# Gated delta, inversion: where the last third's 16-row stages stand, and a 32-row product replaced by transposes

## The chip, the core and the metric

One core of a Trainium2 chip runs the whole program. The metric is the device time of an execution in microseconds (us). Before the change, three timed runs gave a median of 1490.49 us (1485.39 to 1509.91). TensorE is PE in the profile, VectorE DVE, ScalarE ACT, GpSimd POOL and SyncE SP.

## The reference, cut to what matters

The program is a stack of eight layers on 1024 tokens of 256 features: attention, a gated feed-forward layer with ternary weights, gated delta, and others. The change lies in gated delta alone, six heads over 1024 tokens, with keys of 32 and values of 64 numbers:

```python
def _step(S, xs):
    qt, kt, vt, gt, bt = xs
    S = S * jnp.exp(gt)[..., None, None]
    pred = jnp.einsum('bhk,bhkv->bhv', kt, S)
    delta = (vt - pred) * bt[..., None]
    S = S + jnp.einsum('bhk,bhv->bhkv', kt, delta)
    return (S, jnp.einsum('bhk,bhkv->bhv', qt, S))
```

The kernel doesn't step token by token. It takes 128 tokens at a time, and within them every `delta` depends on the earlier ones, which is a triangular system. Its matrix, one plus a strictly triangular 128x128 matrix A, has to be inverted for each of 6 heads x 8 pieces of 128 tokens, 48 in all. The inverse T is kept transposed.

## The kernel before

`gated_delta` runs in blocks of code with a barrier between them. The block that matters builds T for the 48 matrices. It treats them in three thirds of `CB` = 16 matrices (b = 0, 1, 2; heads 0 and 1, 2 and 3, 4 and 5).

- Blocks of 16 rows on the diagonal are inverted on DVE by substitution (`substitute`), first for thirds 0 and 1 together, then, beside PE's work on those, for third 2.
- From 16 to 32 rows: `x16(b)` multiplies A by T, ACT keeps the result (`keep_x16`), `y16(b)` multiplies by T again, DVE adds it (`add_y16`). Each is 64 products of 32x32 tiles with 16 columns. `turn_rows` on DVE then makes the transposed blocks.
- From 32 to 64 rows: `x32(b)` (32 products), ACT's `keep_x32`, and `y32(b)`. y32 makes the new off-diagonal blocks. It has 16 products (L1648) for one block as it is, `T64[group(1), :, group(0)]`, put in place by `join_first` out of PSUM, and 32 products (L1652) for two blocks transposed, `TT[group(q), :, group(q + 1)]`, put in place by `join`. A group is 32 partitions.
- From 64 to 128 rows: `x64(b)`, `keep_x64`, `y64(b)`, each 16 products of 64x64 tiles, and a copy of the result to `TT`. For the last third these come in two halves of 8 products (`x64_last`, `y64_last`).
- `w_features(f, half)` multiplies T by the keys: f = 0 for thirds 0 and 1, f = 1 for third 2. The block of code ends with it.

Every fp32 product stands in the trace as two matmuls and two weight loads. `keep_busy(pe, bank, n)` issues n products of 128x128 by 128x512 whose results nobody reads. There are no transfers in this block.

The order on each engine is the order in which the code of the engine issues. Each engine takes its instructions in order, and one that waits for a semaphore holds those behind it. PE goes through x16, y16, x32 and y32 of thirds 0 and 1, with keep-busy products behind each, and then through the rest of all three thirds without any. Semaphores of the change: `joined[b]` counts the two copies of `join(b)`, `joined_first` the calls of `join_first`, `t32_done` those of `add_y16`; `x64_waits(b)` waits for the first two.

## Time and profile before

| | |
|---|---|
| median of the timed runs | 1490.49 us |
| the timed runs | 1485.39, 1490.49, 1509.91 us |
| the profiled execution | 1484.38 us |
| its span, first to last instruction | 1482.7 us |
| mean granted clock of TensorE | 0.945 |
| PE busy | 1353.4 us, 91% of the span |
| DVE busy | 891.5 us, 60% |
| ACT busy | 696.5 us, 47% |
| instruction packets of the queue q8 | 108, 1.77 MB |

The shares are means over the whole program. The inversion's block of code begins about 425 us after the span's start and ends about 495 us after it. A row of the timeline merges instructions that follow each other on one line of the kernel: its start, its length from the first start to the last end, the count, and in brackets how long the engine was idle ahead of it and what it waited for ("issue": nothing that the profile shows). The granted clock of PE is 1.00 at 2.4 GHz and 0.50 at 1.2 GHz.

### The profile page before, as it was taken

Reading aid. Unit: us, or ns where it says so; the run is one execution under the profiler, and the core shown is the slowest. Engines: PE = TensorE matmul, PEld = TensorE weight load, DVE = VectorE, ACT = ScalarE, POOL = GpSimd, SP = SyncE. Lnnn points to the kernel's source line nnn. Section 1 sums busy time; section 2 is a strip of 40 time slices with the busy share of each in tenths; the row PEclk is TensorE's granted clock in tenths of the full one; section 3 lists DMA queues with packets and bytes.
Section 4 is the critical chain, followed back from the end, with each engine's and each line's share of the span. In section 5 each row is a group of like instructions: output and inputs, shape, how many; then the busy total and the mean of one; then the engine's idle time right before and its main releaser. Section 6 shows DMA issues by size and latency. Waiting matters only on the chain. (4 is left out here: it accounts for less than half of the span.)

```text
span 1482.7 us, 32896 instructions
## 1 busy us (share of the span) xinstructions
PE 1353.4 (91%) x13705; PEld 749.8 (51%) x13705; DVE 891.5 (60%) x2142; ACT 696.5 (47%) x1042; POOL 277.6 (19%) x343
## 2 busy tenths in 40 slices
PE   7999997988679988989999989988699999989989
PEld 3355554464347773644555464445245555564436
DVE  3899994647484456649999555323455555526331
ACT  5577786636463226446777732102344444442110
POOL 4331431001510000043000001101433433200210
PEclk9999998999888989999999989999699999999999
DMA  3223301000300000032221030002100000000000
GB/s 88 66 35 68 68 3 32 2 2 0 114 2 4 16 1 15 1 61 34 37 42 24 3 104 0 0 9 48 20 12 17 15 13 15 7 1 1 1 0 29
DMA packets 33958, 37.48 MB, mean 25 GB/s; under 512 B 9153, under 2 KB 24626, under 8 KB 33810
## 3 DMA queue, kind: packets, MB, share of 16 engines
q1 hardware_dynamic: 33810, 35.39, 10.8%
q8 instruction: 108, 1.77, 0.5%
q14 instruction: 40, 0.33, 0.1%
HBM read 18.43 MB, written 1.07 MB: 13 GB/s over the span
## 5 line engine op out<-in xcount | busy, mean ns | idle before, releaser
L586 DVE TENSOR_REDUCE row_max_pieces<-psum 128x1 f32<-128x512 f32 (+3 forms) x672 | 407.0, 646 | 122.7 <-PE psum L481 120.4
L685 ACT ACTIVATE probs<-psum 128x1024 f32<-128x1024 f32 (+7 forms) x384 | 343.8, 900 | 219.7 <-PE psum L481 219.3
L535 PE MATMUL psum<-probs,v_ones 128*32 128x256 f32 (+1 forms) x2688 | 239.1, 376 | 8.6 <-POOL probs L470 4.2
L481 PE MATMUL psum<-q_all,k_head 97*32 97x512 f32 (+3 forms) x1536 | 193.8, 497 | 3.5 <-issue 3.5
L481 PE MATMUL psum<-k_stack,q_stack 96*32 96x512 bf16 x2048 | 162.7, 387 | 5.3 <-DVE row_max_pieces L586 3.1
L481 PE MATMUL psum<-q_stack,k_stack 97*32 97x512 bf16 x2048 | 160.8, 385 | 0.0
L535 PEld LDWEIGHTS psum<-probs,v_ones 128*32 128x32 f32 x2688 | 88.4, 109 | 85.3 <-POOL probs L470 20.9
L481 PE MATMUL psum<-k_head_bf,q_all_bf 80*32 80x512 bf16 (+3 forms) x768 | 95.3, 342 | 5.6 <-POOL q_all_bf L2511 3.7
L481 PEld LDWEIGHTS psum<-q_all,k_head 97*32 97x32 f32 x1536 | 79.2, 110 | 35.0 <-issue 9.3
L481 PEld LDWEIGHTS psum<-k_stack,q_stack 96*32 96x32 bf16 x2048 | 58.1, 97 | 72.1 <-DVE row_max_pieces L586 20.4
L481 PEld LDWEIGHTS psum<-q_stack,k_stack 97*32 97x32 bf16 x2048 | 59.2, 97 | 50.8 <-ACT probs L685 3.7
L2103 PE MATMUL psum<-lora_in,arena 128*128 128x512 f32 (+1 forms) x192 | 80.0, 595 | 3.4 <-DVE lora_in L2181 3.4
L2135 ACT ACTIVATE silu<-psum 128x512 f32<-128x512 f32 x44 | 26.3, 597 | 118.6 <-PE psum L2103 118.6
L2193 DVE TENSOR_TENSOR gate_weighted<-psum,weight_rows 128x512 f32<-128x512 f32 (+1 forms) x48 | 33.1, 690 | 78.6 <-PE psum L2103 78.5
L2053 PE MATMUL psum<-xn_features,arena 128*128 128x512 f32 (+1 forms) x192 | 79.4, 594 | 0.0
L481 PEld LDWEIGHTS psum<-k_head_bf,q_all_bf 80*32 80x32 bf16 x768 | 37.3, 97 | 52.1 <-issue 24.5
L318 PE MATMUL psum<-xn_parts,w_up_signs 128*128 128x512 bf16 x192 | 49.2, 394 | 10.5 <-DVE xn_parts L367 10.5
L470 POOL TENSOR_SCALAR_AFFINE_SELECT probs<-probs 128x128 f32<-128x128 f32 x128 | 36.9, 293 | 114.5 <-ACT probs L685 114.5
L2115 POOL TENSOR_TENSOR mixed_hidden<-slot_hidden 128x512 f32<-128x512 f32 x22 | 27.8, 1265 | 160.0 <-DVE slot_hidden L2198 160.0
L2103 PEld LDWEIGHTS psum<-lora_in,arena 128*128 128x128 f32 (+1 forms) x192 | 32.2, 181 | 46.8 <-issue 39.8
L2053 PEld LDWEIGHTS psum<-xn_features,arena 128*128 128x128 f32 (+1 forms) x192 | 32.4, 181 | 42.3 <-issue 40.7
L2508 POOL TENSOR_TENSOR q_all<-by_cos_over_by_sin,by_sin_moved 64x512 f32<-64x512 f32 x32 | 40.7, 1270 | 65.2 <-DVE row_max_pieces L586 39.5
(358 smaller groups left out, 2079.7 us busy)
## 6 DMA issues: line engine op xcount, KB each, us to landing
q_stack<-arena SPq DMA_DIRECT2D x32, 96.0 KB, 2.6
k_stack<-arena SPq DMA_DIRECT2D x32, 96.0 KB, 2.6
arena<-gd_g_sums SPq DMA_DIRECT2D x6, 512.0 KB, 6.1
q_stack<-arena SPq DMA_DIRECT2D x32, 64.0 KB, 2.3
k_stack<-arena SPq DMA_DIRECT2D x32, 64.0 KB, 2.3
x_tokens<-in_x SPq DMA_DIRECT2D x4, 256.0 KB, 3.4
k_stack<-arena SPq DMA_DIRECT2D x32, 32.0 KB, 2.3
q_stack<-arena SPq DMA_DIRECT2D x32, 32.0 KB, 2.1
```

The source lines that it names most:

```text
L318: last = pe.matmul(psum[:, 2 * b + j, :], w[:, k, e * P:(e + 1) * P], XP[:, part, k, cols(half)], start=(part == 0 and k == 0), stop=(part ...
L470: pool.affine_select(out=own, in_=own, compare_op=ALU.is_ge, fill=0.0, base=0, pattern=[[1, P]], channel_multiplier=-1).then_inc(masked, 1)
L481: last = pe.matmul(o[j:j + 32], by[:, j:j + 32], rows, **flags)
L535: last = pe.matmul(psum[32 * g:32 * g + VW, PVB, a - g * D:D], V[:, c, h, :], pr[:, n % PB, a:(g + 1) * D], start=(c == 0), stop=(c == (2 ...
L586: last = dve.reduce_max(mx[:, h % 2, qt, i:i + 1], o[:, 0:plain], AX.X)
L685: act.activation(pr[:, n % PB, q_from(c):], psum[:, 2 * (n % 2):2 * (n % 2) + 2, :].rearrange("p a n -> p (a n)")[:, q_from(c):], ACT.Exp, ...
L2053: pe.matmul(psum[rows, 2 * (p % BUF) + j, :], w[wb][:, kk, features], XNT[:, kk, cols], start=(kk == 0), stop=False, skip_group_check=True)
L2103: last = pe.matmul(psum[rows, 2 * (p % BUF) + j, :], w[wl][:, features], Z[:, j, k, cols], start=False, stop=True, skip_group_check=True)
L2115: pool.tensor_tensor(MX[:, f, cols], H[:, 0, f, cols], H[:, 1, f, cols], ALU.add).then_inc(mixed, 1)
L2135: act.activation(sil[:, i % 2, :], psum[:, 2 * (p % BUF), :], ACT.Silu).then_inc(silu, 1)
L2193: last = dve.tensor_tensor(gc[rows, i % 2, :], psum[rows, 2 * (p % BUF) + 1, :], CB[rows, k, cols], ALU.mult)
L2508: pool.tensor_tensor(Q[0:RD, h % QSLOTS, cols(half)], t[0:RD, i % 3, :], moved[:, i % 3, :], ALU.add).then_inc(added, 1)
```

## The change

One of the three products of y32 goes. The block that `join_first` put in place is the transpose of one that `join` puts in place, so `join_first` becomes a transpose on DVE, which waits for `joined[b]`. On PE, x16(2) and y16(2) move up, among the y32 stages of thirds 0 and 1, each with two keep-busy products behind it. x32(2) and y32(2) each move up one place. Both halves of `x64_last` come ahead of `w_features(0, ...)`, both halves of `y64_last` behind it. On ACT, `keep_x16(2)` comes ahead of the joins, and the copies of third 2 move up. On DVE, `add_y16(2)` and `turn_rows(1)` now stand behind a `join_first` each, and the copy of the first y64, which ACT did, comes to DVE.

```diff
@@ -1591,8 +1591,10 @@
                     for q in range(4):
                         copy(TT[group(q), blk(b), group(q)], MA[n][group(q), s:s + CB, :], **kw).then_inc(columns_placed, 1)
 
-                def join_first(copy, b, **kw):
-                    copy(T64[group(1), blk(b), group(0)], bank(b, 0)[group(1)], **kw).then_inc(joined_first, 1)
+                def join_first(dve, b):
+
+                    dve.wait_ge(joined[b], 1)
+                    dve.transpose(T64[group(1), blk(b), group(0)], TT[group(0), blk(b), group(1)]).then_inc(joined_first, 1)
 
                 def join(copy, b, **kw):
                     for q in (0, 2):
@@ -1645,9 +1647,6 @@
                             pe.wait_ge(x_kept, 2 * (b + 1))
                             pe.wait_ge(t_turned[slot_of(b * CB)[0]], 3)
                             for i, c in enumerate(chunks(b)):
-                                pe.matmul(bank(b, 0)[group(1), i], t_columns(1, c), X32[group(1), b, i],
-                                          start=True, stop=True)
-                            for i, c in enumerate(chunks(b)):
                                 for q in (1, 3):
                                     last = pe.matmul(bank(b, 1)[group(q - 1), i], X32[group(q), b, i],
                                                      t_columns(q, c), start=True, stop=True)
@@ -1691,37 +1690,45 @@
 
                         pe.wait_ge(swept[0], T16)
                         keep_busy(pe, 6, kept_busy)
-                        for stage in (x16, y16, x32, y32):
+                        for stage in (x16, y16):
                             for b in range(2):
                                 stage(b)
-                                keep_busy(pe, 6, 2 if stage in (x16, y16) else 1)
+                                keep_busy(pe, 6, 2)
+                        for b in range(2):
+                            x32(b)
+                            keep_busy(pe, 6, 1)
                         x16(2)
+                        keep_busy(pe, 6, 2)
+                        y32(0)
+                        keep_busy(pe, 6, 1)
+                        y16(2)
+                        keep_busy(pe, 6, 2)
+                        y32(1)
+                        keep_busy(pe, 6, 1)
                         x64_waits(0)
                         for i in range(CB):
                             x64(0, i)
-                        y16(2)
+                        x32(2)
                         x64_waits(1)
                         y64_waits(0)
                         for i in range(CB):
                             x64(1, i)
                             y64(0, i)
-                        x32(2)
+                        y32(2)
                         y64_waits(1)
                         for i in range(CB):
                             y64(1, i)
-                        y32(2)
+                        x64_waits(2)
+                        pe.wait_ge(joined[2], 2)
+                        for half in range(2):
+                            for i in range(CB // 2):
+                                x64_last(half, i)
                         w_features(0, 0)
                         w_features(0, 1)
-                        x64_waits(2)
-                        for i in range(CB // 2):
-                            x64_last(0, i)
-                        y64_waits(2)
-                        for i in range(CB // 2):
-                            x64_last(1, i)
-                            y64_last(0, i)
-                        y64_waits(3)
-                        for i in range(CB // 2):
-                            y64_last(1, i)
+                        for half in range(2):
+                            y64_waits(2 + half)
+                            for i in range(CB // 2):
+                                y64_last(half, i)
                         for half in range(NH2):
                             w_features(1, half)
                         keep_busy(pe, 0, kept_busy // 2)
@@ -1756,27 +1763,21 @@
                             act.wait_ge(t32_done, b + 1)
                             place_rows(act.activation, b, **copy)
                             keep_x32(b)
+                        keep_x16(act, 2)
                         for b in range(2):
                             act.wait_ge(y_in, b + 1)
-                            join_first(act.activation, b, **copy)
                             join(act.activation, b, **copy)
-                        keep_x16(act, 2)
-                        keep_x64(0)
-                        keep_x64(1)
-                        act.wait_ge(y64_in, 1)
-                        act.activation(TT[lo, blk(0), hi], half_bank(0)[lo], ACT.Copy).then_inc(y64_kept[0], 1)
                         act.wait_ge(t32_done, 3)
                         place_rows(act.activation, 2, **copy)
+                        keep_x64(0)
                         keep_x32(2)
-                        act.wait_ge(y_in, 3)
-                        join_first(act.activation, 2, **copy)
-                        keep_w(0, 0)
-                        keep_w(0, 1)
+                        keep_x64(1)
                         for half in range(2):
                             act.wait_ge(x64_in, 3 + half)
                             act.activation(last_half(T64, half)[hi], last_bank(half)[hi], ACT.Copy).then_inc(x64_kept, 1)
-                        for half in range(NH2):
-                            keep_w(1, half)
+                        for f in range(2):
+                            for half in range(NH2):
+                                keep_w(f, half)
 
                     @block.vector
                     def _(dve):
@@ -1794,17 +1795,22 @@
                         substitute(dve, 1, range(11, T16 - 1))
                         turn_t_blocks(dve, 1)
                         dve.wait_ge(t_turned[0], 3)
-                        for b in range(2):
-                            place_columns(dve.tensor_copy, b)
+                        place_columns(dve.tensor_copy, 0)
+                        join_first(dve, 0)
+                        place_columns(dve.tensor_copy, 1)
                         add_y16(dve, 2)
                         dve.wait_ge(t32_done, 3)
+                        join_first(dve, 1)
                         turn_rows(dve, 1)
                         dve.wait_ge(t_turned[1], 3)
                         place_columns(dve.tensor_copy, 2)
-                        dve.wait_ge(y64_in, 2)
-                        dve.tensor_copy(TT[lo, blk(1), hi], half_bank(1)[lo]).then_inc(y64_kept[1], 1)
-                        dve.wait_ge(y_in, 3)
-                        join(dve.tensor_copy, 2)
+                        for b in range(2):
+                            dve.wait_ge(y64_in, b + 1)
+                            dve.tensor_copy(TT[lo, blk(b), hi], half_bank(b)[lo]).then_inc(y64_kept[b], 1)
+                            if not b:
+                                dve.wait_ge(y_in, 3)
+                                join(dve.tensor_copy, 2)
+                                join_first(dve, 2)
                         for half in range(2):
                             dve.wait_ge(y64_in, 3 + half)
                             dve.tensor_copy(last_half(TT[:, :, hi], half)[lo], last_bank(half)[lo]).then_inc(y64_kept[2], 1)
```

The line numbers after the change differ: x16 is L1623 before and L1625 after, y16 L1632 and L1634, x32 L1640 and L1642, y32's transposed blocks L1652 and L1651, x64 L1664 and L1663, `join` L1599 and L1601. L1049 is `keep_busy` in both.

On PE, from the last keep-busy product behind x32(1), before (`minus_a_blocks_155` belongs to thirds 0 and 1, `minus_a_blocks_156` and `arena` alone to third 2; the count is of products):

```order
L1049 MATMUL psum<-xn_features,identity 128x512
L1648 MATMUL psum<-a_times_t,minus_a_blocks_155 32x32 x16
L1652 MATMUL psum<-minus_a_blocks_155,a_times_t 32x32 x32
L1049 MATMUL psum<-xn_features,identity 128x512
L1648 MATMUL psum<-a_times_t,minus_a_blocks_155 32x32 x16
L1652 MATMUL psum<-minus_a_blocks_155,a_times_t 32x32 x32
L1049 MATMUL psum<-xn_features,identity 128x512
L1623 MATMUL psum<-arena 32x16 x64
L1664 MATMUL psum<-t_first_half,arena 64x64 x16
L1632 MATMUL psum<-a_times_t,minus_a_blocks_156 32x16 x64
L1664 MATMUL psum<-t_first_half,arena 64x64
```

And after:

```order
L1049 MATMUL psum<-xn_features,identity 128x512
L1625 MATMUL psum<-arena 32x16 x64
L1049 MATMUL psum<-xn_features,identity 128x512 x2
L1651 MATMUL psum<-minus_a_blocks_155,a_times_t 32x32 x32
L1049 MATMUL psum<-xn_features,identity 128x512
L1634 MATMUL psum<-a_times_t,minus_a_blocks_156 32x16 x64
L1049 MATMUL psum<-xn_features,identity 128x512 x2
L1651 MATMUL psum<-minus_a_blocks_155,a_times_t 32x32 x32
L1049 MATMUL psum<-xn_features,identity 128x512
L1663 MATMUL psum<-t_first_half,arena 64x64 x16
L1642 MATMUL psum<-arena 32x32 x32
L1663 MATMUL psum<-t_first_half,arena 64x64
```

x16 of the third 2 (L1625) and its y16 (L1634) now stand ahead of a y32 stage each, with two keep-busy products behind them; the 16 products of L1648 are gone; behind x64(0) comes x32(2) in place of y16(2).

On DVE, behind the last substitution of third 2, before:

```order
L1100 STREAM_TRANSPOSE arena<-t_blocks_158 128x32x32
L1102 STREAM_TRANSPOSE minus_a_blocks_156<-t_blocks_158 128x32x32
L1592 COPY t_inverse_transposed<-minus_a_blocks_155 32x16x32 x8
L1581 SCALAR_TENSOR_TENSOR arena<-psum,rows_from_160,arena 128x16x16
L1106 STREAM_TRANSPOSE minus_a_blocks_156<-arena 128x1024
L1592 COPY t_inverse_transposed<-minus_a_blocks_156 32x16x32 x4
L1805 COPY t_inverse_transposed<-psum 64x16x64
L1599 COPY t_inverse_transposed<-psum 32x16x32 x2
L1810 COPY t_inverse_transposed<-psum 64x2x4x64 x2
```

And after:

```order
L1100 STREAM_TRANSPOSE arena<-t_blocks_158 128x32x32
L1102 STREAM_TRANSPOSE minus_a_blocks_156<-t_blocks_158 128x32x32
L1592 COPY t_inverse_transposed<-minus_a_blocks_155 32x16x32 x4
L1597 STREAM_TRANSPOSE t_first_half<-t_inverse_transposed 32x16x32
L1592 COPY t_inverse_transposed<-minus_a_blocks_155 32x16x32 x4
L1581 SCALAR_TENSOR_TENSOR arena<-psum,rows_from_160,arena 128x16x16
L1597 STREAM_TRANSPOSE t_first_half<-t_inverse_transposed 32x16x32
L1106 STREAM_TRANSPOSE minus_a_blocks_156<-arena 128x1024
L1592 COPY t_inverse_transposed<-minus_a_blocks_156 32x16x32 x4
L1809 COPY t_inverse_transposed<-psum 64x16x64
L1601 COPY t_inverse_transposed<-psum 32x16x32 x2
L1597 STREAM_TRANSPOSE t_first_half<-t_inverse_transposed 32x16x32
```

The three transposes of L1597 are `join_first`; the first two stand ahead of the column copies of third 1 and of `turn_rows(1)` (L1106). The copy of a y64 (64x16x64) comes twice, the first time from ACT, with the joins of third 2 (32x16x32, twice) behind it.

## Rows read from the trace of the kernel before

**Rows 1.** The page's parts 1 and 3: busy time by engine, and the instruction queue

```profile
PE 1353.4 (91%) x13705; PEld 749.8 (51%) x13705; DVE 891.5 (60%) x2142; ACT 696.5 (47%) x1042; POOL 277.6 (19%) x343
...
q8 instruction: 108, 1.77, 0.5%
```

**Rows 2.** Busy us (count) by stretch: PE, PEld, DVE, ACT, POOL; clock, DMA, GB/s

```profile
462.85:468.30 5.45, 4.84 (x292) 4.54 (x291) 0.18 (x1) 2.25 (x4) 0.00 (x0) 1.00 0.03 6
470.60:482.90 12.30, 12.29 (x253) 11.94 (x253) 2.24 (x4) 4.47 (x6) 0.00 (x0) 0.50 0.01 3
482.90:486.20 3.30, 3.30 (x69) 2.88 (x65) 1.37 (x2) 1.19 (x2) 0.00 (x0) 0.56 0.02 5
```

**Rows 3.** PE's timeline before the change's place

```profile
446.58 0.25 PE L1632 MATMUL psum<-a_times_t,minus_a_blocks 32*32 32x16 f32 x9 [0.29 <-issue]
446.76 1.98 PE L1049 MATMUL psum<-xn_features,identity 128*128 128x512 f32 x4
448.68 1.14 PE L1632 MATMUL psum<-a_times_t,minus_a_blocks 32*32 32x16 f32 x115
450.13 0.30 PE L1632 MATMUL psum<-a_times_t,minus_a_blocks 32*32 32x16 f32 x13 [0.31 <-issue]
...
452.28 1.20 PE L1640 MATMUL psum<-diagonal_blocks,arena 32*32 32x32 f32 x64
```

**Rows 4.** PE's timeline from the y32 stage of third 0 to the last w product

```profile
457.66 1.11 PE L1652 MATMUL psum<-minus_a_blocks,a_times_t 32*32 32x32 f32 x59
...
462.85 1.26 PE L1623 MATMUL psum<-arena 32*32 32x16 f32 x128
464.11 2.05 PE L1664 MATMUL psum<-t_first_half,arena 64*64 64x64 f32 x32
...
466.85 1.22 PE L1632 MATMUL psum<-a_times_t,minus_a_blocks 32*32 32x16 f32 x124 [0.53 <-issue]
...
470.61 0.36 PE L1681 MATMUL psum<-t_inverse_transposed,t_first_half 64*64 64x64 f32 x1 [2.17 <-issue]
...
474.10 1.92 PE L1640 MATMUL psum<-arena 32*32 32x32 f32 x64
475.95 3.67 PE L1681 MATMUL psum<-t_inverse_transposed,t_first_half 64*64 64x64 f32 x32
479.55 1.75 PE L1648 MATMUL psum<-a_times_t,minus_a_blocks 32*32 32x32 f32 x29
...
481.25 1.74 PE L1652 MATMUL psum<-minus_a_blocks,a_times_t 32*32 32x32 f32 x58
482.91 3.34 PE L1615 MATMUL psum<-t_inverse_transposed,k_beta_eg 128*32 128x128 f32 x64
...
490.90 1.94 PE L1615 MATMUL psum<-t_inverse_transposed,k_beta_eg 128*32 128x128 f32 x32
```

**Rows 5.** Busy time by stretch, as rows 2, around instruction packets

```profile
450.10:456.64 6.54, 6.51 (x149) 3.65 (x149) 6.17 (x14) 3.01 (x5) 0.00 (x0) 1.00 0.02 5
455.75:456.85 1.10, 1.10 (x8) 0.34 (x9) 1.10 (x2) 1.05 (x3) 0.00 (x0) 1.00 0.06 15
464.00:465.50 1.50, 1.50 (x36) 1.44 (x26) 0.00 (x0) 0.39 (x1) 0.00 (x0) 1.00 0.06 11
467.95:469.35 1.40, 0.41 (x15) 0.20 (x4) 1.20 (x2) 0.00 (x0) 0.00 (x0) 0.78 0.06 12
```

**Rows 6.** DVE's timeline of the same stretch

```profile
454.22 1.97 DVE L1100 STREAM_TRANSPOSE arena<-t_blocks 128x1024 f32<-128x1024 f32 x1
...
457.85 3.54 DVE L1592 COPY t_inverse_transposed<-minus_a_blocks 32x512 f32<-32x512 f32 x8
...
468.64 1.25 DVE L1106 STREAM_TRANSPOSE minus_a_blocks<-arena 128x1024 f32<-128x1024 f32 x1
...
479.66 1.22 DVE L1805 COPY t_inverse_transposed<-psum 64x1024 f32<-64x1024 f32 x1 [7.97 <-PE psum L1681]
483.03 1.40 DVE L1599 COPY t_inverse_transposed<-psum 32x512 f32<-32x512 f32 x2 [2.16 <-PE psum L1652]
```

## Prediction

> **What bounds the kernel now.** The page's first part says TensorE: 13,705 matmuls over 91% of the span, with as many weight loads [rows 1]. That is an average over many stages; the change touches one, the inversion in gated delta. Its PE timeline comes next. Up to 456.65 us the new program has the same instructions on every engine, so I compare the stretch from there to the end of the last w product, 490.90 + 1.94 = 492.84 [rows 4]: 36.2 us, 2.4% of the run. PE is the engine to follow: it is busy for 4.84 of the 5.45 us to 468.30 and for 12.29 of the 12.30 from 470.60 [rows 2].
>
> In that timeline the reader should see three things.
>
> First, small idle gaps that the profile puts down to "issue", so to no other engine: 0.29 us before 446.58, 0.31 before 450.13, 0.53 before 466.85, 2.17 before 470.61 [rows 3, 4]. They stand at a fixed count. From 446.58 to 450.13 are 9 + 4 + 115 = 128 matmuls [rows 3], and the weight loads beside them. From 466.85 to the next gap are 124 of y16 and 3 of the following stage. I read them as waiting for instructions: the instruction queue moved 108 packets [rows 1], and 27,410 matmul and load records over 108 is 254 each. One packet is in flight in the stretch 464.00 to 465.50, the next in 467.95 to 469.35 (11 and 12 GB/s [rows 5]); PE resumes 1.35 and 1.26 us after these end. From one resumption to the next is 3.55 us (446.58 to 450.13) to 3.76 us (466.85 to 470.61): the quickest that 128 matmuls can follow each other. Products of 16 columns need 1.26 us for 128 [rows 4], so two such stages with little else between them run dry.
>
> Second, the granted clock. It is 1.00 (2.4 GHz) from 462.85 to 468.30, and 0.50 (1.2 GHz) for all of 470.6 to 482.9, although PE is busy throughout; in the w products after 482.9 it returns (mean 0.56) [rows 2]. The last 128x512 keep-busy product ahead of the fall ends where x16 begins, at 462.85 [rows 4]; behind it come x16, x64, two gaps and y16.
>
> Third, what half clock costs: x32 takes 1.85 us (474.10 to 475.95) instead of 1.20; y64 alone 3.60 (475.95 to 479.55) against 2.05 for x64, its like; the last two thirds of y32 1.74 against 1.11 [rows 3, 4].
>
> **The change, part by part.** *Removed:* in each y32 the first 16 of 48 products (L1648), 479.55 to 481.25, 1.70 at half clock [rows 4], so about 0.85 at full clock, three times; ACT's three copies of them go too. *Added on DVE:* three 32x512 transposes. No row shows that form. The 128x1024 one of a plain view took 1.25 us (L1106), that of three-dimensional views 1.97 (L1100) [rows 6]; half the elements gives 0.62 to 0.98. I take 0.8, the form lying nearer the second. *Added on PE:* four keep-busy products, 4 x 0.96 (1.92 for two [rows 3]). *Moved:* x16 and y16 of the last third up between the y32 stages; both halves of the last x64 ahead of the w products, the last y64 behind them, so that ACT's copies lie under w.
>
> PE from 456.65 at full clock, each by its row's length [rows 3, 4]: x16 1.26, two keep-busy 1.92, y32 1.11, keep-busy 0.96, y16 1.26 (1.22 for 124 of 128), 1.92, 1.11, 0.96: 10.50. Then x64 2.05, x32 1.20, paired x64/y64 1.75 (half of 470.61 to 474.10), y32 1.11, y64 2.05, last x64 2.05, w 1.64 (half of the 3.27 from 482.91 to 486.18, nearly all at half clock), last y64 2.05, w 1.94. Sum 26.3.
>
> *Instruction gaps.* To 456.65 there are 149 matmuls since the 450.13 gap [rows 5], so 21 into a packet's 128. x16 comes at once and reaches the next edge after 107 of its 128, at 457.7. That packet is in flight at 455.75 to 456.85 [rows 5]; 1.35 later is 458.2: a gap of 0.5. Then the edges fall 37 matmuls into y16 (462.8; the earliest by the 3.76 spacing is 462.0), 33 into the second y32 (466.1; earliest 466.5) and 63 into x32 (470.8; earliest 470.3). About 0.8 in all, against 2.70 before. From both sides: nothing, or the old 2.70.
>
> *DVE and ACT.* join_first(b) now waits on ACT's join(b), with the column copies, add_y16(2) and turn_rows(1) queued behind. y32(0) ends at 461.4 with the gap in; ACT's first join copy takes about 0.7 (DVE's like, L1599, 1.40 for two [rows 6]) and the transpose 0.8: 462.9. Four column copies of 0.44 (3.54 for eight [rows 6]) bring it to 464.7, where add_y16, whose y16 ended at 463.7, runs at once; x32(2) needs it at 470, with 4 us to spare. join_first(1), behind the second y32 at 467.1, and turn_rows (1.25) end about 469.9; the last y32 needs them at 473. Without that cover each 1 us late would be 1 us on PE. At the end DVE's chain is 1.22 + 1.40 [rows 6] + 0.8 = 3.4 us, beside y32 and y64 on PE: 1.11 + 2.05 = 3.2 at full clock, 1.74 + 3.60 = 5.3 at half. A stall of up to 0.5 then, none at half clock.
>
> *The clock.* After the last keep-busy product (it ends at 468.1) come, at full clock, 10.2 us of 64x64 and 32x32 products until w. Such products did not bring the clock back over 12.3 us [rows 2], and the fall came in a stretch of them, though with two gaps in it. Between "no fall" and "at half to the end" I take a fall near the end of the paired stage and a return late in w, as the row of 482.9 shows. It costs y32 0.63, y64 1.55, the last x64 1.55, w 1.63: 5.4.
>
> Sum: 26.3 + 0.8 + 5.4 = 32.5 against 36.2: 3.7 us less. The profiled execution took 1484.4 us (span 1482.7 and 1.7 around it), so 1480.7 for one like it. The timed runs are 1485.4, 1490.5 (the median, 6.1 above the profiled one) and 1509.9. The three lowest of these four average 1486.8, so I predict 1486.8 - 3.7 = 1483 and leave out the one 19 us apart.
>
> **The rivals.**
> *The clock holds* (chance 0.20). With the gaps gone PE has no idle time over 0.5 us. If only idle time drops the clock, the 5.4 goes and DVE's 0.5 comes: 26.3 + 0.8 + 0.5 = 27.6, 8.6 less, 1478.2. Against it: 12.3 us busy without a return. The Trainium skill, "TensorE: Matmul & The Clock Gate", section "HAM oscillation — how this bites in real kernels", ties the fall to gaps in which PE idles; by that rule this is the case to expect. The trace agrees in that the fall stood at a gap, not in that a busy PE stayed at half clock.
>
> *The gaps stay* (0.12). If they are something else, or only move, 2.70 - 0.8 = 1.9 comes back: 1.8 less, 1485.0. For it: the packet's share of DMA time is small. Against it: the even count of 128 and the fixed 1.3 us behind a packet. The Trainium skill, "Runtime: NRT & Kernel Launch", section "Instruction fetch mechanics", holds that the crossing from one block of instructions to the next is mostly hidden; by that rule the gaps would not be supply. The 2.17 us row disagrees with it here.
>
> *Slower* (0.10). The clock falls right behind the last keep-busy product and doesn't come back in the stage. Half clock then costs x32 0.65, pairs 1.74, y32 0.63, three 64x64 stages 4.65, w 1.63 and 1.94: 11.2, in place of 5.4. 26.3 + 0.8 + 11.2 = 38.3, 2.1 slower, 1488.9. It turns slower from 36.2 - 27.1 = 9.1 us of half-clock cost. For it: PE gets 4 x 0.96 = 3.8 us of keep-busy products more, and loses only 3 x 0.85 = 2.6 us of first products. Against it: w brought the clock back before.
>
> **How the numbers follow.** Forecast 0.58 (a fall somewhere from the pairs to the last x64; 2 to 6 us less), and the rivals as above. The range runs from the clock that holds, counted on the profiled execution (1475.8), to the slower case on the median (1492.6): 1475 to 1493. A measurement of this kernel can tell about 2% from no change, here 30 us; that is most of the 36.2 us touched, so all four cases lie within it. Faster by over 2%: 0.01. Within: 0.97. Slower: 0.02, for runs like the 1509.9 one.
>
> **What would show it.** Right: the gap before 470.61 is gone from the new trace, at most about 0.8 us of "issue" between the moved 16-row stages; the joins' transposes at 0.6 to 1.0 us; PE never idle on DVE before the second x64; a half-clock stretch that begins behind the last keep-busy product and ends in w; the end of the last w product some 32 us after the start of x16. Wrong: an "issue" gap over 1 us, a clock at 1.00 throughout, or PE waiting for `first_blocks_joined`. A change of more than 9 us in either direction would mean that something outside this stage moved.

## The result, and the profile after

The median after is 1484.18 us (1475.80 to 1508.75, 20 runs), before it is 1489.79 (1485.39 to 1512.93, 20 runs); the ratio is 0.9965, with a 95% interval of 0.9948 to 0.9981. That is 5 us less, 3 to 8 by the interval: no difference by the 2% that a measurement of this kernel can tell, and close to the forecast of 1483. (Some executions, whatever the kernel, are 15 to 25 us longer: the ratios leave them out but for one run of after_again and two of the runs of before beside e10, and the profiles of e3 and e10 are of such executions, at half clock for some 70 us that end 18.8 us ahead of the stretch, where after's last half clock ended 18.7 us ahead of it.)

The page of the kernel after, parts 1 and 3, beside [rows 1]: 88 matmuls fewer, and as many instruction packets.

```profile
PE 1354.3 (91%) x13617; PEld 744.6 (50%) x13617; DVE 894.9 (60%) x2146; ACT 693.7 (47%) x1038; POOL 277.1 (19%) x343
...
q8 instruction: 108, 1.77, 0.5%
```

PE's timeline of the stretch after, from x16(2) to the last w product, beside [rows 4]:

```profile
455.44 1.08 PE L1625 MATMUL psum<-arena 32*32 32x16 f32 x107
457.44 0.37 PE L1625 MATMUL psum<-arena 32*32 32x16 f32 x21 [0.93 <-issue]
...
461.84 1.26 PE L1634 MATMUL psum<-a_times_t,minus_a_blocks 32*32 32x16 f32 x128
...
464.94 0.69 PE L1651 MATMUL psum<-minus_a_blocks,a_times_t 32*32 32x32 f32 x31
465.78 0.70 PE L1651 MATMUL psum<-minus_a_blocks,a_times_t 32*32 32x32 f32 x33 [0.15 <-issue]
...
470.85 0.24 PE L1663 MATMUL psum<-t_first_half,arena 64*64 64x64 f32 x1 [0.18 <-issue]
...
472.86 1.13 PE L1651 MATMUL psum<-minus_a_blocks,a_times_t 32*32 32x32 f32 x58
474.21 0.28 PE L1651 MATMUL psum<-minus_a_blocks,a_times_t 32*32 32x32 f32 x6 [0.22 <-issue]
474.42 2.08 PE L1680 MATMUL psum<-t_inverse_transposed,t_first_half 64*64 64x64 f32 x32
476.92 3.00 PE L1669 MATMUL psum<-t_first_half,arena 64*64 64x64 f32 x32 [0.43 <-issue]
479.86 3.64 PE L1617 MATMUL psum<-t_inverse_transposed,k_beta_eg 128*32 128x128 f32 x64
483.43 2.56 PE L1686 MATMUL psum<-t_inverse_transposed,t_first_half 64*64 64x64 f32 x32
485.92 1.94 PE L1617 MATMUL psum<-t_inverse_transposed,k_beta_eg 128*32 128x128 f32 x32
```

The stretch runs from 455.44 to 485.92 + 1.94 = 487.86: 32.4 us, where it took 36.2 before. The 2.17 us gap is gone, and small ones stand at counted places (107 matmuls into x16, 31 into the second y32, where 33 was counted). The windows of the same stretch, with the columns of [rows 2], show the clock:

```profile
455.44:477.70 22.26, 20.36 (x667) 15.54 (x666) 13.61 (x22) 7.81 (x13) 0.00 (x0) 1.00 0.01 4
477.70:484.50 6.80, 6.80 (x96) 6.07 (x95) 0.20 (x1) 2.38 (x4) 0.00 (x0) 0.50 0.01 2
484.50:487.90 3.40, 3.40 (x58) 3.09 (x57) 1.37 (x2) 0.59 (x1) 0.00 (x0) 1.00 0.00 0
```

At half clock are 6.8 us. Before, it was this one window of 17.1 us:

```profile
468.70:485.80 17.10, 15.19 (x309) 14.62 (x313) 5.44 (x8) 5.66 (x8) 0.00 (x0) 0.50 0.01 3
```

DVE's timeline after, beside [rows 6], has the transposes (L1597) at 0.70 us each:

```profile
461.52 0.70 DVE L1597 STREAM_TRANSPOSE t_first_half<-t_inverse_transposed 32x512 f32<-32x512 f32 x1 [3.15 <-ACT t_inverse_transposed L1601]
...
472.97 1.22 DVE L1809 COPY t_inverse_transposed<-psum 64x1024 f32<-64x1024 f32 x1 [1.98 <-PE psum L1680]
474.52 1.40 DVE L1601 COPY t_inverse_transposed<-psum 32x512 f32<-32x512 f32 x2 [0.34 <-PE psum L1651]
475.95 0.70 DVE L1597 STREAM_TRANSPOSE t_first_half<-t_inverse_transposed 32x512 f32<-32x512 f32 x1
```

The last of them ends at 476.65, and x64_last starts at 476.92. So the 0.43 us ahead of it, which the trace puts down to "issue", is the wait for `join_first(2)`.

The profiled execution took 1483.16 us, only 1.2 less than that of before, though the stage ends 5.0 us earlier (3.8 of it in the stretch). Windows of 1035 to 1080 us, before and then after, show where that went: a later stage, which the change doesn't touch, was at half clock for longer in this execution (mean 0.54, not 0.66). After is 4.7 us ahead at 1024 us and 1.2 us ahead at 1089 us.

```profile
1035.00:1080.00 45.00, 32.31 (x181) 11.98 (x185) 19.91 (x64) 18.26 (x28) 18.82 (x21) 0.66 0.09 17
```

```profile
1035.00:1080.00 45.00, 34.60 (x183) 12.18 (x187) 19.15 (x64) 15.16 (x22) 19.07 (x22) 0.54 0.09 17
```

So the stretch, from the profile, is what the experiments compare, and the ratio stands beside it.

### The profile page after: what moved, and what is told of

Its sections match the earlier page's. It is cut to its first block and busy times, and to the rows that moved or that the text cites. A ratio compares the mean times of both kernels' runs of the same rounds, so it can differ in the third digit from the quotient of the medians.

```text
span 1481.4 us, 32721 instructions
## 1 busy us (share of the span) xinstructions
PE 1354.3 (91%) x13617; PEld 744.6 (50%) x13617; DVE 894.9 (60%) x2146; ACT 693.7 (47%) x1038; POOL 277.1 (19%) x343
## 5 line engine op out<-in xcount | busy, mean ns | idle before, releaser
L2141 ACT ACTIVATE silu<-psum 128x512 f32<-128x512 f32 x44 | 26.3, 597 | 118.6 <-PE psum L2109 118.6
L2059 PEld LDWEIGHTS psum<-xn_features,arena 128*128 128x128 f32 (+1 forms) x192 | 32.4, 181 | 42.3 <-issue 40.7
```

The lines of the kernel that those rows point to most:

```text
L2059: pe.matmul(psum[rows, 2 * (p % BUF) + j, :], w[wb][:, kk, features], XNT[:, kk, cols], start=(kk == 0), stop=False, skip_group_check=True)
L2141: act.activation(sil[:, i % 2, :], psum[:, 2 * (p % BUF), :], ACT.Silu).then_inc(silu, 1)
```

## The experiments

The stretch always runs from the end of the keep-busy product behind x32(1) to the end of the last w product. "Idle" is the longest single time in which PE idled after its last keep-busy product ahead of the clock's first fall, up to that fall or while it came (where the clock didn't fall: after the last such product of the stretch).

| kernel | stretch, us | idle, us | at half clock, us | ratio to before, interval |
|---|---|---|---|---|
| before | 36.2 | 2.17 | 17.1 | |
| after | 32.4 | 0.43 | 6.8 | 0.9965, 0.9948 to 0.9981 |
| after_again | 31.9 | 0.52 | 6.8 | 1.001, 0.9966 to 1.0055 |
| e1_transposes_only | 32.7 | 0.41 | 17.1 | 0.9958, 0.9906 to 1.001 |
| e1_again | 33.5 | 0.37 | 19.0 | 0.9985, 0.997 to 1.0001 |
| e3_busy_only | 35.7 | 1.50 | 6.8 | 1.0016, 0.9993 to 1.0038 |
| e9_transposes_busy | 34.7 | 1.50 | 12.3 | 0.9953, 0.9917 to 0.9989 |
| e7_order_no_transposes | 30.4 | 0.27 | 0 | 0.9971, 0.9956 to 0.9985 |
| e10_last_product | 28.2 | 0.17 | 0 | 0.9918, 0.9867 to 0.997 |
| e2_no_new_busy | 36.1 | 2.26 | 20.5 | 0.996, 0.9904 to 1.0016 |
| e8_late_only | 34.8 | 1.99 | 13.6 | 0.9993, 0.9976 to 1.0009 |
| e6_busy_late | 30.3 | none | 0 | 0.9943, 0.9927 to 0.9958 |
| e4_edges_moved | 29.3 | 0.37 | 0 | one run |
| e5_before_edges_moved | 34.7 | 0.94 | 13.7 | one run |

The two kernels that were profiled twice came out 0.6 and 0.7 us apart; differences below 1 us are not read.

### Are the gaps late instructions?

**e4 and e5: the same work, packet edges moved.** Ahead of the block, 32 small products (64 matmuls) go into both kernels.

```diff
+                        for _ in range(32):
+                            pe.matmul(psum[group(0), 7, 0:T16], ident[group(0), group(0)], XNT[group(0), 0, 0:T16],
+                                      start=True, stop=True)
                         pe.wait_ge(swept[0], T16)
```

> The changed kernel with 32 more products of 32x32 tiles and 16 columns (64 matmuls) whose results nobody reads, ahead of the first keep-busy products of the block, where PE waits 8.8 us for DVE anyway. Theory (the gaps are instruction supply, one packet per 128 matmuls): the gap inside x16(2), after 107 of its 128 matmuls in the changed kernel, stands after 43, and the earlier ones move by 64 matmuls too. Rival (the gaps belong to a place in the program, such as the pipeline or a semaphore): it stays after 107. The stretch stays within 1 us of 32.4.

> The kernel before with the same 32 small products (64 matmuls) ahead of the block's first keep-busy products, in PE's wait for DVE. Theory (instruction supply): the gap that stood 4 matmuls into y16(2) moves 64 matmuls up, over x64(0), to about 100 of x16(2)'s 128, and the one of 2.17 us, 3 matmuls into the paired x64/y64, moves to about 67 of y16(2)'s 128. Rival (the gap of 2.17 us is the start of the paired stage waiting for something): it stays ahead of the paired stage's second products.

PE's timeline of e4, and then of e5:

```profile
455.25 0.47 PE L1642 MATMUL psum<-diagonal_blocks,arena 32*32 32x32 f32 x17 [0.39 <-issue]
...
463.10 0.60 PE L1651 MATMUL psum<-minus_a_blocks,a_times_t 32*32 32x32 f32 x26 [0.29 <-issue]
...
466.95 0.43 PE L1634 MATMUL psum<-a_times_t,minus_a_blocks 32*32 32x16 f32 x28 [1.24 <-issue]
...
474.79 0.24 PE L1663 MATMUL psum<-t_first_half,arena 64*64 64x64 f32 x1 [0.18 <-issue]
...
480.39 2.04 PE L1669 MATMUL psum<-t_first_half,arena 64*64 64x64 f32 x32 [0.37 <-issue]
...
486.25 1.94 PE L1617 MATMUL psum<-t_inverse_transposed,k_beta_eg 128*32 128x128 f32 x32
```

```profile
467.38 0.42 PE L1623 MATMUL psum<-arena 32*32 32x16 f32 x26 [0.94 <-issue]
...
471.24 1.04 PE L1632 MATMUL psum<-a_times_t,minus_a_blocks 32*32 32x16 f32 x60 [0.42 <-issue]
```

In e4 the gap after 107 of x16's matmuls is gone and new ones stand 38 into y32 and 100 into y16. From the gap 47 into x32(0) (ahead of 455.25) to the one in y32 are 255 matmuls, twice 128 but for one; the edge between them, counted at 43 of x16's, brought no idle time. From y32's gap to y16's are 26 + 2 + 100 = 128. In e5 the 2.17 us gap is gone, and the new ones stand where they were counted (102 into x16, 68 into y16). These gaps go with the count of instructions, not with the work: the rival "they stay where they are" falls.

One gap does stay: the 0.18 us ahead of the pairs of x64(1) and y64(0) is the same in e4, with the edges 64 matmuls away. ACT's copy `keep_x64(0)`, for which y64(0) waits, ends 0.25 us ahead of the pairs in both (470.60 in after, 474.54 in e4). So this is a wait for ACT, though the trace says "issue"; in e7 below, at the same place, the trace names ACT. ACT's timeline of after:

```profile
469.58 1.02 ACT L1751 ACTIVATE t_first_half<-psum 64x1024 f32<-64x1024 f32 x1 [0.54 <-PE psum L1663]
```

The stretches moved as well. e4 took 29.3 us (458.89 to 486.25 + 1.94), not within 1 us of after as expected but 3.1 less, with the same work and as much idle time in it (0.29 + 1.24 + 0.18 + 0.37 = 2.08 us, and 1.91 in after): the clock didn't fall. Its window, from x32(1) on:

```profile
456.70:488.20 31.50, 29.42 (x880) 23.32 (x879) 16.72 (x25) 12.88 (x21) 0.00 (x0) 1.00 0.02 4
```

e5 took 34.7 us, 1.5 less than before. So by these two profiles the place of the edges alone goes with up to 3 us, and a difference of that size between kernels whose edges lie differently can't be put down to their work alone.

**e2: without the four new keep-busy products.**

```diff
                         x16(2)
-                        keep_busy(pe, 6, 2)
                         y32(0)
...
                         y16(2)
-                        keep_busy(pe, 6, 2)
                         y32(1)
```

> The changed kernel without the four keep-busy products that it adds behind x16(2) and y16(2); all else as after. Theory (instruction supply and clock): 3.8 us of PE work less, but the packets can't follow: gaps of about 0.9 us inside x16, 0.9 inside y16 and 2.2 inside the second y32, so x64(0) starts only about 1 us earlier than after, and the clock falls earlier. Stretch 33 to 37 against 32.4 after: no gain from taking the work out. Rival (keep-busy products are work on the path like any other): 28.6.

```profile
457.22 0.37 PE L1625 MATMUL psum<-arena 32*32 32x16 f32 x21 [0.67 <-issue]
...
460.94 0.93 PE L1634 MATMUL psum<-a_times_t,minus_a_blocks 32*32 32x16 f32 x88 [0.82 <-issue]
...
464.78 0.85 PE L1651 MATMUL psum<-minus_a_blocks,a_times_t 32*32 32x32 f32 x25 [2.26 <-issue]
```

PE's timeline of e2 has 3.75 us of gaps, where before had 2.70, and the stretch, 36.1 us, is as long as before. The four products don't cost their 3.8 us, they save about as much: they fill time in which instructions are late, and without them the clock falls at 464.1 already, in the 2.26 us gap.

**e8: the two late products of e6 (below) instead of the four early ones.** Its edit is that of e2 and that of e6 together.

> The changed kernel without its four added keep-busy products, but with two late ones, one behind the paired x64/y64 and one behind the last y64 of third 1. The version without any of them took 36.15 us, with 3.75 us of issue gaps and 20.5 us at half clock from 464.1 on; the version with all six took 30.27 with 1.0 us of gaps and none at half clock. Theory (the four early ones fill the time in which instructions are late, and the clock falls where the gaps are): the gaps of 0.6, 0.8 and 2.2 us are back, the clock falls ahead of the pairs again, the two late products bring back at most the second half-clock piece (6.8 us, so 3.4 less, and 1 to 2 us of products more): 33.5 to 35.5 us. Rival (the two late products alone hold the clock, and the early ones only cost their 3.8 us): 28 to 31 us.

34.8 us, with gaps of 0.65, 1.09 and 1.99 us, and half clock from 464.8 to 478.4. The first theory holds: late products alone neither fill the gaps nor hold the clock.

### What each part is worth alone

**e1: the transposes alone, in the order of before.**

```diff
-                                pe.matmul(bank(b, 0)[group(1), i], t_columns(1, c), X32[group(1), b, i],
-                                          start=True, stop=True)
...
-                            join_first(act.activation, b, **copy)
...
                             place_columns(dve.tensor_copy, b)
+                            join_first(dve, b)
...
                         join(dve.tensor_copy, 2)
+                        join_first(dve, 2)
```

> The kernel before with one part of the change alone: join_first becomes a transpose on DVE behind join, and the 16 products of L1648 go from each y32; the order of the stages and the keep-busy products stay. Measured is the stretch from the end of the keep-busy product behind x32(1) to the end of the last w product (36.2 us before, 32.4 after). Theory (instruction supply and clock): the two y32 of thirds 0 and 1 give 2 us, but the packets come no sooner, so the gaps ahead of and inside y16(2) grow by most of it, and the clock falls as before; the third y32, at half clock, gives 1.7. Stretch 34 to 36. Rival (the products taken off PE are the gain): 32.5 to 33.5, as after.

> A second look at the kernel before with join_first as a transpose on DVE (no L1648), order as before. The first one gave a stretch of 32.73 us with 17.1 us of it at half clock, one issue gap of 0.41 us and a wait of 1.26 us for ACT's copy ahead of the last y32. Theory (the removed products alone shorten the stretch, by 2 x 0.85 at full clock, by up to 1.7 at half clock, and by the moved gap): 32 to 33.5 us again, no issue gap over 0.7 us. Rival (the first look was a lucky profile): 34 to 36 us.

The theory of the first text fell and its rival's number came, 32.7; the second profile gives 33.5. PE's timeline of the first:

```profile
462.07 0.42 PE L1625 MATMUL psum<-arena 32*32 32x16 f32 x26 [0.41 <-issue]
...
464.63 2.06 PE L1634 MATMUL psum<-a_times_t,minus_a_blocks 32*32 32x16 f32 x128
...
474.96 1.92 PE L1651 MATMUL psum<-minus_a_blocks,a_times_t 32*32 32x32 f32 x64 [1.26 <-ACT a_times_t L1739]
```

With 64 matmuls fewer ahead of x16 the edges move, y16 runs at half clock without a gap, and the 2.17 us gap is gone without any new order. A wait for ACT's copy, 1.26 us, comes up ahead of the last y32.

**e3: only the four keep-busy products, in the order of before.**

```diff
                         x16(2)
+                        keep_busy(pe, 6, 2)
                         x64_waits(0)
...
                         y16(2)
+                        keep_busy(pe, 6, 2)
                         x64_waits(1)
```

> The kernel before with two keep-busy products behind x16(2) and two behind y16(2), nothing else moved. Theory: the gap ahead of 466.85 goes, the one of 2.17 us shrinks to under 0.7, and the clock falls later than in the kernel before, in or behind the paired x64/y64; 3.8 us more work against about 2 us of gaps and 2 to 4 us of half clock. Stretch 34 to 37. Rival (the keep-busy products alone carry the gain, the order nothing): 32 to 33.

35.7 us, as its theory had it. The clock falls later, at 504.6, but a gap of 1.08 us stays (under 0.7 was expected), and PE then waits for ACT:

```profile
504.65 1.75 PE L1648 MATMUL psum<-a_times_t,minus_a_blocks 32*32 32x32 f32 x29 [1.50 <-ACT a_times_t L1742]
```

**e9: transposes and keep-busy products, without the new order** (the edits of e1 and e3 together).

> The kernel before with the transposes (no L1648) and two keep-busy products behind x16 and two behind y16 of third 2, in the order of before: the whole change without its new order. Theory (the order itself is worth little; what counts is the removed products, and keep-busy products that fill the gaps and let the clock fall later): 32.7 us of the transposes alone, 3.8 us of products more, and 10 us less at half clock (17.1 to about 7, worth 5): 31.5 to 33.5 us. Rival (the new order is what takes PE's waits for ACT's copies, 1.3 to 1.5 us ahead of the last y32 and 0.7 twice in w, out of the path): 34.5 to 36 us, with these three waits in the trace.

34.7 us: the rival's number, and its three waits for ACT (1.50, 0.68, 0.68), in PE's timeline:

```profile
476.43 1.91 PE L1651 MATMUL psum<-minus_a_blocks,a_times_t 32*32 32x32 f32 x64 [1.50 <-ACT a_times_t L1741]
...
483.86 0.27 PE L1669 MATMUL psum<-t_first_half,arena 64*64 64x64 f32 x1 [0.68 <-ACT t_first_half L1775]
```

After has none of the three. With the transposes, the order is worth 34.7 - 32.4 = 2.3 us. How that divides is not shown: e9 has 2.9 us of these waits and 5.5 us more at half clock, and after idles 1.91 us in other places.

**e7: the order and the keep-busy products, without the transposes.**

```diff
+                                pe.matmul(bank(b, 0)[group(1), i], t_columns(1, c), X32[group(1), b, i],
+                                          start=True, stop=True)
...
+                            join_first(act.activation, b, **copy)
                             join(act.activation, b, **copy)
...
-                        join_first(dve, 0)
...
-                        join_first(dve, 1)
...
-                                join_first(dve, 2)
```

> The changed kernel with the three products of y32 kept as they were and join_first again a copy by ACT out of PSUM; the new order and the four added keep-busy products stay. Theory (the removed products cost their own time and shift the edges of the packets): 2 x 0.85 more at full clock, 0.85 to 1.7 more for the last one, so 2.6 to 3.4 us on top of the changed kernel's 31.9 to 32.4: 34.5 to 35.8 us. The gaps then: after 107 of x16's 128 as in the changed kernel (0.4 to 0.9 us), after 5 of y16's matmuls none to 0.3, since y32 and keep-busy products fill the time, and about 0.5 after the second matmul of the second y32. Rival (the order alone carries the gain, the products were hidden work): 32 to 33 us. Third (neither is worth anything without the other): 36 us or more.

No theory expected this: 30.4 us, 1.5 to 2.1 less than the changed kernel, with three products more. By the window of the whole stretch, the clock didn't fall at all:

```profile
458.28:488.60 30.32, 29.40 (x910) 24.34 (x909) 13.11 (x21) 12.52 (x20) 0.00 (x0) 1.00 0.02 4
```

Beside after and after_again the transposes lengthen the stage. That is not so wherever the clock holds: e4, which has them, took 29.3 us, about 1 less than e7. In the old order they shorten it, by 2.7 to 3.5 us alone (e1 against before) and by about 1 us beside the keep-busy products (e9 against e3).

### Why the clock falls

**e6: two more keep-busy products, late**, one behind the pairs, one ahead of the last x64.

```diff
+                        keep_busy(pe, 6, 1)
                         y32(2)
...
+                        keep_busy(pe, 6, 1)
                         x64_waits(2)
```

> The changed kernel with one keep-busy product more behind the paired x64/y64 and one more behind y64(1), ahead of the wait for the last join. Theory (long runs of small products let the clock fall, whether PE idles or not): the clock stays at 1.00 through the stage, or falls for a shorter time than the 6.8 us of the changed kernel; 1.9 us more work, of which 0.4 lies in the wait for DVE, against up to 3.3 us of half clock: stretch 31 to 33. Rival (only idle gaps drop the clock, and there are none over 0.5 us either way): the half-clock time stays near 6.8 us and the stretch grows to 34.

30.3 us at full clock throughout; no wait stands ahead of the last x64, since the second product covers it. Its theory had the clock right (30.3 us is less than its 31 to 33), but since that product also fills idle time, e6 can't tell small products from idle time as the cause. PE's timeline, and the window of the stretch:

```profile
478.33 1.12 PE L1049 MATMUL psum<-xn_features,identity 128*128 128x512 f32 x2
479.39 2.07 PE L1669 MATMUL psum<-t_first_half,arena 64*64 64x64 f32 x32
481.39 1.95 PE L1617 MATMUL psum<-t_inverse_transposed,k_beta_eg 128*32 128x128 f32 x64
```

```profile
456.95:487.20 30.25, 29.23 (x818) 22.47 (x817) 15.22 (x24) 10.76 (x18) 0.00 (x0) 1.00 0.01 3
```

**after_again: the changed kernel once more, beside e6.**

> The changed kernel as it is, on the same chip as the others, for its stretch and half-clock time in another execution. Theory: stretch 31 to 34, gap after 107 of x16(2)'s matmuls again, half-clock time in the stage between 3 and 10 us, as it depends on where the fall comes. Rival (the 32.4 us was a lucky execution): 35 or more.

31.9 us, with a gap of 0.52 in the last y32, the wait of 0.43 ahead of the last x64, and half clock from 479.8 to 486.6, again 6.8 us. Its ratio, 1.001, doesn't repeat the gain of the first timing; the intervals overlap.

```profile
476.09 0.28 PE L1651 MATMUL psum<-minus_a_blocks,a_times_t 32*32 32x32 f32 x6 [0.52 <-issue]
...
478.81 2.82 PE L1669 MATMUL psum<-t_first_half,arena 64*64 64x64 f32 x32 [0.43 <-issue]
```

**e10: only the last y32 keeps its first product.** `join_first(2)` is ACT's copy again; thirds 0 and 1 have the transposes.

```diff
-                            for i, c in enumerate(chunks(b)):
+                            for i, c in enumerate(chunks(b) if b == 2 else ()):
+                                pe.matmul(bank(b, 0)[group(1), i], t_columns(1, c), X32[group(1), b, i],
+                                          start=True, stop=True)
+                            for i, c in enumerate(chunks(b)):
...
                         keep_x64(1)
+                        act.wait_ge(y_in, 3)
+                        act.activation(T64[group(1), blk(2), group(0)], bank(2, 0)[group(1)], ACT.Copy).then_inc(joined_first, 1)
...
-                                join_first(dve, 2)
```

> The changed kernel, but its last y32 (third 2) keeps the first product, copied out of PSUM by ACT as before; thirds 0 and 1 keep the transposes. Up to the last y32 every engine does what it does in the changed kernel, issue gaps included. What differs behind it: 32 matmuls (0.85 us) more in the last y32, and no transpose at the end of DVE's chain, so DVE should be done (1.96 + 1.40 us behind the pairs) before PE is (1.96 + 2.07) and the wait of 0.43 us ahead of the last x64 goes. Theory (the clock falls in the changed kernel because of what stands between the pairs and the last x64, the gap of 0.2 to 0.5 in the last y32 and the wait of 0.43; with the wait gone the clock holds): 0 us at half clock, 32.4 - 3.1 of half clock - 0.43 + 0.85 = 29.7 us, 29 to 30.5. Rival (in the version with all three products the first two y32 stages, 1.7 us longer, held the clock): it falls again near 478, about 7 us at half clock, and the stretch is 32.4 - 0.4 + 0.85 to 1.7 = 32.8 to 33.7 us.

28.2 us (480.47 to 506.68 + 1.94), no half clock, no wait: the theory's outcome on the clock, and less than its 29 to 30.5, in part since the first gap was 0.38 us and the one in the last y32 didn't come. PE's timeline and the window behind the last keep-busy product:

```profile
499.04 1.96 PE L1683 MATMUL psum<-t_inverse_transposed,t_first_half 64*64 64x64 f32 x30
500.95 1.91 PE L1672 MATMUL psum<-t_first_half,arena 64*64 64x64 f32 x30
...
506.68 1.94 PE L1617 MATMUL psum<-t_inverse_transposed,k_beta_eg 128*32 128x128 f32 x32
```

```profile
491.67:508.60 16.93, 16.75 (x450) 15.92 (x449) 8.47 (x12) 8.23 (x13) 0.00 (x0) 1.00 0.01 3
```

So 16.9 us of 64x64, 32x32 and w products ran at full clock, with 0.18 us of idle time in all: a long run of such products by itself didn't bring the fall, which was e6's theory. Without the third transpose the stretch is 3.7 to 4.3 us shorter than in after_again and after.

Whether the transpose brings the fall is not shown. e10 lacks both the wait ahead of the last x64 and the gap in the last y32, though up to that gap it does the work of the changed kernel. And e4, which has the transpose and the wait (0.37 us) but no gap in the last y32, held the clock. So the wait without the gap didn't bring the fall in the one profile that has it so; whether the gap without the wait would, no run shows. Behind the last keep-busy product of the new order PE idled 0.17 us in all in e10, 0.27 in e7 and 0.55 in e4, and the clock held; it idled 0.83 in after and 1.12 in after_again, and the clock fell.

e10 has the shortest stretch, and e6 the ratio best shown, with its whole interval below 0.996. By their intervals both took less time than before, by under 2%; whether either beats the changed kernel in time these runs don't settle.

## Why the prediction was right in size, and where its reasons were not

The stretch was forecast at 32.5 us and took 32.4, but that it came so close is luck: terms that missed cancel. By the rows of after:

- **Instruction gaps**, forecast 0.8: 0.93 + 0.15 + 0.22 = 1.30. Their cause was right (e4, e5), and so were the first two places; the third, 58 matmuls into the last y32, was not in the count. The step that missed is "1.35 later is 458.2: a gap of 0.5": it came to 0.93. The same edge measured 0.38 to 0.93 over after, after_again, e2, e6, e7, e8 and e10, so a time read off one packet is good to half a microsecond. The Trainium skill, "Runtime: NRT & Kernel Launch", section "Instruction fetch mechanics", calls the crossing between blocks of instructions mostly hidden. In this stage it isn't, as 3.75 us in e2 show.
- **A wait for ACT** ahead of the pairs, at nothing in the forecast: 0.18 (e4).
- **DVE's chain at the end**, forecast "up to 0.5 then, none at half clock", and none taken: 0.43. The transposes' size was right (0.70, taken as 0.8). The wait was dropped because half clock was expected there, and the clock had not yet fallen. It is one of the prediction's own signs of being wrong, "PE waiting for `first_blocks_joined`", which is the semaphore `joined_first`.
- **Half clock**, forecast 5.4: by e6's rows at full clock, x64_last 3.00 - 2.07, w 3.64 - 1.95, y64_last 2.56 - 2.08 give 3.1. e4, with the same work at full clock, is shorter by as much. The fall, forecast near the end of the paired stage (472.9), came at 477.7, so that y32 and y64 ran at full clock; the return, forecast late in w, came at 484.5, in y64_last.
- **Work at full clock**, forecast 26.3: the rest, 32.4 - 1.3 - 0.2 - 0.4 - 3.1 = 27.4. The rows up to x64(0) took 10.95 beside their gaps, for 10.50. The pairs took 2.01 (470.85 to 472.86) where half of a half-clock row gave 1.75, and w 1.95 (e6) for 1.64, as "nearly all at half clock" was too much.

The failed step is the reason given for the fall: "10.2 us of 64x64 and 32x32 products until w. Such products did not bring the clock back". That they don't bring it back says nothing on whether they drop it, and e10 ran 16.9 us of them at full clock. In all ten profiles with a fall (before among them), PE had idled after its last keep-busy product, 0.37 us or more in one piece, and the clock fell in such idle time or up to 2.5 us behind it (after: 476.92 and 477.70); e6, e7 and e10 had no such idle time and no fall. The rule of the Trainium skill, "TensorE: Matmul & The Clock Gate", section "HAM oscillation — how this bites in real kernels", is that idle gaps of PE bring the fall. These profiles agree in where the falls stand; they differ in that the longest idle pieces ahead of them were 0.37 to 2.26 us, shorter than the gaps that the section names, and here the measurement decides. Idle time in one piece is not all of it, as e4 idled for 0.37 us and kept its clock.

The rival "the clock holds" was nearer in the mechanism, but its time didn't come: in the changed kernel the clock fell, and whether by the gap in the last y32, the wait for the third transpose or both together stays open. "Slower" was not near: the clock fell 10.2 us behind the last keep-busy product, not right behind it.

In "Slower" the prediction also set the products against each other at their own time, 0.96 and 0.85 us each at full clock. e1, e4 and e5 show what that left out: products also set where the packets' edges fall. In e1 the large gap goes even in the old order, and e4 and e5 are 3.1 and 1.5 us shorter for moved edges. And the sum has no large wait for ACT in the new order; e9 shows that with the transposes the old order has three, 2.9 us in all, and after shows none of them.

## What to carry to other kernels

Before short idle times of PE are called cheap, ask what the clock does behind them: here the changed kernel idled 0.83 us in three pieces behind its last keep-busy product and then paid 3.1 us of half clock, and the same work with 0.55 us of idle time there (e4) paid none. Parts of a change are not additive: each one moves instruction edges and waits, so undo each part alone in the finished kernel, and time the finished kernel once with its edges moved. Where instructions come late, a filler product costs little, and work added or taken out ahead of that place moves the gap.

## What was not expected of the hardware

In this stage 128 matmuls with their loads are a fixed unit: PE's instruction gaps stand that far apart wherever it falls in the program (e4, e5), at 0.15 to 2.3 us each where there is one, and the same edge's gap varied by half a microsecond between executions. Half clock, once there, held through busy time: PE was busy for all 6.80 us from 477.70 to 484.50. And small products alone didn't bring it: e10 ran 16.9 us of them at full clock.
